# An attention and mixture-of-experts block on 8 cores: the first loads issued from three engines' queues, and the order lists rearranged

## The diff under test

Three kinds of transfer leave SyncE's list. The scale's weights (CA, 256 KB) and the first two x tiles (256 KB) are issued by ScalarE ahead of its table load; x of chunks 1 to 3 (three times 512 KB) by GpSimd ahead of its list. All other loads stay on SyncE, in a new order. The lists of TensorE, ScalarE, VectorE and GpSimd are rearranged: at the start `wmean 0` and `proj 0 0` move forward and `wmean 1` back, and in the later stages neighbours change places. The diff shows the first lines of each list; the rest of each holds the same stages as before.

```diff
 LOADS = [
-    ("ident",), ("CA",), ("wqkv", 0), ("x", 0, 0), ("x", 0, 1), ("wqkv", 1), ("SA",), ("angles", 0), ("x", 1),
-    ("b1",), ("wo",), ("mask",), ("x", 2), ("x", 3), ("wgt",), ("bgt",), ("wga",), ("angles", 1), ("angles", 2),
-    ("modB",), ("angles", 3), ("weights", 0), ("weights", 1), ("weights", 2), ("weights", 3), ("weights", 4),
...
+    ("ident",), ("wqkv", 0), ("x", 0, 1), ("wqkv", 1), ("SA",), ("mask",), ("angles", 0), ("b1",),
+    ("angles", 1), ("bgt",), ("wgt",), ("angles", 2), ("wga",), ("angles", 3), ("wo",),
+    ("modB",), ("weights", 0), ("b2",), ("weights", 1), ("weights", 2), ("weights", 3), ("weights", 4),
...
 PE_ORDER = [
-    ("XT", 0, 0), ("wmean", 0), ("XT", 0, 1), ("wmean", 1), ("proj", 0, 0), ("proj", 0, 1), ("proj", 0, 2),
-    ("wbias",), ("XT", 1), ("XT", 2), ("proj", 1, 0), ("XT", 3), ("proj", 1, 1), ("proj", 1, 2), ("proj", 2, 0),
...
+    ("wmean", 0), ("XT", 0, 0), ("proj", 0, 0), ("XT", 0, 1), ("wmean", 1), ("wbias",), ("proj", 0, 1),
+    ("proj", 0, 2), ("XT", 1), ("XT", 2), ("proj", 1, 0), ("proj", 1, 1), ("XT", 3), ("proj", 1, 2),
...
 ACT_ORDER = [
-    ("XT", 0, 0), ("XT", 0, 1), ("root", 0), ("proj", 0, 0), ("root", 1), ("proj", 0, 1), ("proj", 0, 2),
-    ("wbias",), ("XT", 1), ("proj", 1, 0), ("XT", 2), ("root", 2), ("XT", 3), ("proj", 1, 1), ("proj", 1, 2),
...
+    ("XT", 0, 0), ("XT", 0, 1), ("root", 0), ("proj", 0, 0), ("wbias",), ("proj", 0, 1), ("root", 1),
+    ("proj", 0, 2), ("XT", 1), ("root", 2), ("XT", 2), ("proj", 1, 0), ("proj", 1, 1), ("proj", 1, 2),
...
 DVE_ORDER = [
-    ("stats", 0), ("wc", 0), ("silu",), ("wc", 1), ("SA",), ("scales", 0), ("stats", 1), ("srow",),
-    ("scales", 1), ("consts",), ("stats", 2), ("queries", 0), ("ropeQ", 0), ("scales", 2), ("queries", 1),
...
+    ("wc", 0), ("stats", 0), ("SA",), ("scales", 0), ("wc", 1), ("stats", 1), ("silu",), ("scales", 1),
+    ("consts",), ("stats", 2), ("queries", 0), ("ropeQ", 0), ("scales", 2), ("queries", 1), ("stats", 3),
...
 POOL_ORDER = [
-    ("ropeK", 0), ("ropeK", 1), ("ropeK", 2), ("wo",), ("ropeK", 3), ("own", 0), ("own", 1), ("own", 2),
-    ("split", 0), ("own", 3), ("split", 1), ("split", 2), ("split", 3), ("split", 4), ("split", 5),
...
+    ("ropeK", 0), ("ropeK", 1), ("ropeK", 2), ("wo",), ("ropeK", 3), ("own", 0), ("own", 1), ("split", 0),
+    ("split", 1), ("own", 2), ("own", 3), ("split", 2), ("split", 3), ("split", 4), ("split", 5), ("split", 6),
...
                 for kind, *where in LOADS:
                     if kind == "ident":
                         sp.dma_start(ident_sb[:], io["ident"]).then_inc(l_ident, 16)
-                    elif kind == "CA":
-                        load_modulation(CA, l_ca)
...
             @block.scalar
             def _(act):
+                act.dma_start(wmodA_raw[:, MOD_A[CA] * KD:(MOD_A[CA] + 1) * KD, :], io["wmodA"][MOD_A[CA]]).then_inc(l_ca, 16)
+                act.dma_start(x_tok[:, 0, 0:2], io["x"][0][:, 0:2]).then_inc(l_x0[0], 16)
                 act.preload_act_table_set("natural_log_exp_and_others")
...
+                for c in range(1, CHUNKS):
+                    pool.dma_start(x_tok[:, c], io["x"][c]).then_inc(l_xtok[c], 16)
                 for kind, *where in POOL_ORDER:
```

More of the change, by code:

```diff
@@ L93 @@
 LOADS = [
-    ("ident",), ("CA",), ("wqkv", 0), ("x", 0, 0), ("x", 0, 1), ("wqkv", 1), ("SA",), ("angles", 0), ("x", 1),
-    ("b1",), ("wo",), ("mask",), ("x", 2), ("x", 3), ("wgt",), ("bgt",), ("wga",), ("angles", 1), ("angles", 2),
-    ("modB",), ("angles", 3), ("weights", 0), ("weights", 1), ("weights", 2), ("weights", 3), ("weights", 4),
-    ("b2",), ("weights", 5), ("weights", 6), ("weights", 7), ("weights", 8), ("gates",), ("weights", 9),
-    ("rows", 0), ("weights", 10), ("rows", 1), ("weights", 11), ("weights", 12), ("rows", 2), ("rows", 3),
+    ("ident",), ("wqkv", 0), ("x", 0, 1), ("wqkv", 1), ("SA",), ("mask",), ("angles", 0), ("b1",),
@@ L99 @@
+    ("angles", 1), ("bgt",), ("wgt",), ("angles", 2), ("wga",), ("angles", 3), ("wo",),
+    ("modB",), ("weights", 0), ("b2",), ("weights", 1), ("weights", 2), ("weights", 3), ("weights", 4),
+    ("weights", 5), ("weights", 6), ("weights", 7), ("weights", 8), ("gates",), ("weights", 9), ("rows", 0),
+    ("rows", 1), ("weights", 10), ("rows", 2), ("weights", 11), ("rows", 3), ("weights", 12),
 ]
 PE_ORDER = [
-    ("XT", 0, 0), ("wmean", 0), ("XT", 0, 1), ("wmean", 1), ("proj", 0, 0), ("proj", 0, 1), ("proj", 0, 2),
@@ L120 @@
-    ("gT",), ("down", 19), ("up", 21), ("up", 22), ("down", 20), ("down", 21), ("up", 23), ("up", 24),
-    ("down", 22), ("up", 25), ("down", 23),
+    ("wmean", 0), ("XT", 0, 0), ("proj", 0, 0), ("XT", 0, 1), ("wmean", 1), ("wbias",), ("proj", 0, 1),
+    ("proj", 0, 2), ("XT", 1), ("XT", 2), ("proj", 1, 0), ("proj", 1, 1), ("XT", 3), ("proj", 1, 2),
+    ("proj", 2, 0), ("proj", 2, 1), ("KT", 0), ("QT", 0), ("proj", 2, 2), ("S", 0, 0, 0), ("garow",),
[11 rows of a table added]
+    ("down", 1), ("up", 4), ("up", 5), ("up", 6), ("down", 2), ("up", 7), ("down", 3), ("LNT", 3), ("down", 4),
@@ new lines @@
+    ("down", 5), ("down", 6), ("up", 8), ("up", 9), ("down", 7), ("up", 10), ("up", 11), ("up", 12),
+    ("down", 8), ("down", 9), ("up", 13), ("down", 10), ("up", 14), ("down", 11), ("down", 12), ("up", 15),
+    ("logits",), ("down", 13), ("up", 16), ("down", 14), ("up", 17), ("down", 15), ("up", 18), ("up", 19),
+    ("up", 20), ("down", 16), ("down", 17), ("down", 18), ("up", 21), ("up", 22), ("gT",), ("down", 19),
+    ("down", 20), ("up", 23), ("down", 21), ("up", 24), ("down", 22), ("up", 25), ("down", 23),
@@ L122 @@
 ]
 ACT_ORDER = [
-    ("XT", 0, 0), ("XT", 0, 1), ("root", 0), ("proj", 0, 0), ("root", 1), ("proj", 0, 1), ("proj", 0, 2),
-    ("wbias",), ("XT", 1), ("proj", 1, 0), ("XT", 2), ("root", 2), ("XT", 3), ("proj", 1, 1), ("proj", 1, 2),
[7 rows of a table removed]
-    ("LNT", 2), ("T", 3, 7), ("O", 3), ("x1T", 2), ("hidden", 2), ("hidden", 3), ("hidden", 4), ("hidden", 5),
-    ("hidden", 6), ("LNT", 3), ("hidden", 7), ("hidden", 8), ("hidden", 9), ("hidden", 10), ("x1T", 3),
-    ("hidden", 11), ("hidden", 12), ("hidden", 13), ("hidden", 14), ("hidden", 15), ("hidden", 16),
@@ L137 @@
-    ("hidden", 17), ("hidden", 18), ("gexp",), ("hidden", 19), ("hidden", 20), ("hidden", 21), ("hidden", 22),
-    ("hidden", 23), ("hidden", 24), ("hidden", 25),
+    ("XT", 0, 0), ("XT", 0, 1), ("root", 0), ("proj", 0, 0), ("wbias",), ("proj", 0, 1), ("root", 1),
+    ("proj", 0, 2), ("XT", 1), ("root", 2), ("XT", 2), ("proj", 1, 0), ("proj", 1, 1), ("proj", 1, 2),
+    ("XT", 3), ("proj", 2, 0), ("proj", 2, 1), ("KT", 0), ("root", 3), ("QT", 0), ("proj", 2, 2), ("garow",),
[6 rows of a table added]
+    ("LNT", 2), ("T", 3, 7), ("x1T", 2), ("O", 3), ("hidden", 2), ("hidden", 3), ("hidden", 4), ("hidden", 5),
@@ L139 @@
+    ("hidden", 6), ("LNT", 3), ("hidden", 7), ("hidden", 8), ("hidden", 9), ("hidden", 10), ("hidden", 11),
+    ("hidden", 12), ("hidden", 13), ("x1T", 3), ("hidden", 14), ("hidden", 15), ("hidden", 16), ("hidden", 17),
+    ("hidden", 18), ("hidden", 19), ("gexp",), ("hidden", 20), ("hidden", 21), ("hidden", 22), ("hidden", 23),
+    ("hidden", 24), ("hidden", 25),
 ]
 DVE_ORDER = [
-    ("stats", 0), ("wc", 0), ("silu",), ("wc", 1), ("SA",), ("scales", 0), ("stats", 1), ("srow",),
-    ("scales", 1), ("consts",), ("stats", 2), ("queries", 0), ("ropeQ", 0), ("scales", 2), ("queries", 1),
[7 rows of a table removed]
@@ L151 @@
[L151 to L155, removed]
@@ L156 @@
-    ("hidden", 21), ("gb",), ("hidden", 22), ("split", 9), ("hidden", 23), ("evict", 0, 0), ("hidden", 24),
-    ("evict", 0, 1), ("split", 10), ("hidden", 25),
+    ("wc", 0), ("stats", 0), ("SA",), ("scales", 0), ("wc", 1), ("stats", 1), ("silu",), ("scales", 1),
+    ("consts",), ("stats", 2), ("queries", 0), ("ropeQ", 0), ("scales", 2), ("queries", 1), ("stats", 3),
[7 rows of a table added]
+    ("split", 3), ("hidden", 0), ("hidden", 1), ("low", 2), ("O", 3), ("hidden", 2), ("Y", 3), ("hidden", 3),
+    ("norm", 3), ("hidden", 4), ("hidden", 5), ("hidden", 6), ("low", 3), ("hidden", 7), ("hidden", 8),
@@ L158 @@
+    ("hidden", 9), ("hidden", 10), ("hidden", 11), ("gb",), ("hidden", 12), ("hidden", 13), ("split", 4),
+    ("hidden", 14), ("split", 5), ("hidden", 15), ("split", 6), ("split", 7), ("hidden", 16), ("hidden", 17),
+    ("hidden", 18), ("most",), ("shares",), ("hidden", 19), ("gates",), ("gT",), ("hidden", 20), ("hidden", 21),
+    ("split", 8), ("split", 9), ("hidden", 22), ("hidden", 23), ("evict", 0, 0), ("hidden", 24),
+    ("evict", 0, 1), ("hidden", 25), ("split", 10),
 ]
 POOL_ORDER = [
-    ("ropeK", 0), ("ropeK", 1), ("ropeK", 2), ("wo",), ("ropeK", 3), ("own", 0), ("own", 1), ("own", 2),
@@ L162 @@
-    ("split", 0), ("own", 3), ("split", 1), ("split", 2), ("split", 3), ("split", 4), ("split", 5),
-    ("split", 6), ("split", 7), ("split", 8), ("split", 9), ("split", 10),
```

(3 more changed lines are left out.)

## The program it belongs to

```python
mod = (silu(c) @ wmod).reshape(B, 6, 1, -1)
sa, ca, ga, sb, cb, gb = (mod[:, n] for n in range(6))     # shift, scale and gate, twice
ga, gb = clamped(ga), clamped(gb)                          # sign kept, size at least 0.25
h = layernorm(x) * (1 + ca) + sa
k, v, q = rope(h @ Wk.T), h @ Wv.T, rope(einsum('btd,hkd->bhtk', h, Wq))
x = x + ga * (causal_softmax(q @ k.T * HS**-0.5) @ v) @ Wo.T
h = layernorm(x) * (1 + cb) + sb
e = gelu(einsum('td,edf->etf', h, W1) + b1)
x = x + gb * einsum('te,etd->td', gate(h), einsum('etf,efd->etd', e, W2) + b2)
```

## Where the time went without the edit

| | before |
|---|---|
| median of 3 runs | 270.5 us |
| profiled execution, its own time | 271.38 us |
| span of the slowest core in the profile | 269.8 us |
| spans of the 8 cores | 268.2 to 269.8 us |
| granted TensorE clock, as a share of full speed | 0.997 to 1.000 |
| TensorE matmul busy | 262.3 us (97%) |
| VectorE busy | 179.6 us (67%) |
| ScalarE busy | 137.1 us (51%) |
| GpSimd busy | 134.9 us (50%) |
| TensorE's share of the chain that ended last | 90% |
| DMA's share of that chain | 3% |

### Profiler output for the unedited kernel

The page is one execution under the profiler, slowest core; times in us unless marked ns, Lnnn a source line. Parts: engine busy times, 40 slices in busy tenths (PEclk is TensorE's granted clock), DMA queues, the critical chain, the costliest instruction groups (busy, mean ns, idle before and its releaser), DMA issues.

```text
span 269.8 us, 3930 instructions; the slowest of 8 cores (268.2 to 269.8 us)
## 1 busy us (share of the span) xinstructions
PE 262.3 (97%) x1359; PEld 222.6 (82%) x1359; DVE 179.6 (67%) x413; ACT 137.1 (51%) x261; POOL 134.9 (50%) x106
## 2 busy tenths in 40 slices
PE   8799999999999999999999999999999999999994
PEld 8677677888898999888888888888888888888884
DVE  2698988998645555695568548647737846855754
ACT  2246346566796576673535354544444444445350
POOL 0007962934034204735348747765855854883800
PEclk9999999999999999999999999999999999999999
DMA  5995000041121300422719358232242223222002
GB/s 124 268 305 183 0 0 1 2 157 29 53 78 25 134 0 2 157 81 86 160 67 240 142 133 173 63 109 78 77 155 80 78 88 148 80 78 78 2 0 78
DMA packets 10515, 25.58 MB, mean 95 GB/s; under 512 B 2656, under 2 KB 3072, under 8 KB 10496
## 3 DMA queue, kind: packets, MB, share of 16 engines
q1 hardware_dynamic: 10496, 25.34, 31.4%
HBM read 24.79 MB, written 0.54 MB: 94 GB/s over the span
## 4 chain that ended last, share of the span: by engine, by line
PE 90%; DMA 3%; DVE 2%; ACT 1%; issue 1%; SPq 1%; DVEq 0%; ACTq 0%
PE bank L467 11%; PE bank L468 11%; PE bank L495 11%; PE bank L469 11%; PE bank L496 11%; PE bank L497 11%; PE bank L649 6%; PE bank L584 6%; PE bank L634 3%; DMA w_q<-wqT_dram 3%; PE bank L616 2%; PE bank L618 2%; PE bank L617 2%; PE bank L445 1%; PE bank L568 1%
## 5 line engine op out<-in xcount | busy, mean ns | idle before, releaser
L1078 DVE TENSOR_TENSOR h_lo<-g_sb,h_hi 128x512 fp32r<-128x512 f32 (+1 forms) x72 | 68.2, 952 | 58.8 <-ACT h_hi L800 58.5
L797 ACT ACTIVATE g_sb<-bank,b_cols 128x512 f32<-128x512 f32 (+1 forms) x72 | 46.3, 643 | 85.4 <-PE bank L469 85.1
L1262 POOL TENSOR_TENSOR w_lo<-w_raw,w_hi 128x512 fp32r<-128x512 f32 x32 | 41.5, 1298 | 89.3 <-DVE w_hi L1088 89.3
L495 PE MATMUL bank<-h_hi,w_hi 128*128 128x512 f32 (+1 forms) x152 | 54.4, 358 | 0.0
L496 PE MATMUL bank<-h_hi,w_lo 128*128 128x512 f32 (+1 forms) x152 | 54.0, 356 | 0.0
L497 PE MATMUL bank<-h_lo,w_hi 128*128 128x512 f32 (+1 forms) x152 | 54.0, 355 | 0.0
L467 PE MATMUL bank<-h_hi,w_hi 128*128 128x512 f32 (+1 forms) x144 | 53.5, 372 | 0.0
L468 PE MATMUL bank<-h_lo,w_hi 128*128 128x512 f32 (+1 forms) x144 | 52.7, 366 | 0.0
L469 PE MATMUL bank<-h_hi,w_lo 128*128 128x512 f32 (+1 forms) x144 | 52.6, 365 | 0.0
L1263 POOL TENSOR_TENSOR w_lo<-w_raw,w_hi 128x512 fp32r<-128x512 f32 x32 | 47.4, 1481 | 0.0
L800 ACT ACTIVATE h_hi<-bank,b_cols 128x512 fp32r<-128x512 f32 (+1 forms) x72 | 45.9, 637 | 0.0
(11 more groups left out here) (177 smaller groups left out, 332.1 us busy)
## 6 DMA issues: line engine op xcount, KB each, us to landing
w_raw<-w_dram SPq DMA_DIRECT2D x32, 512.0 KB, 3.4
g_rows<-gates_scratch SPq DMA_DIRECT2D x8, 256.0 KB, 5.6
x_tok<-x_dram SPq DMA_DIRECT2D x3, 512.0 KB, 10.1
angles<-angles_dram SPq DMA_DIRECT2D x4, 256.0 KB, 7.1
wmodB_raw<-wmodB_dram SPq DMA_DIRECT2D x1, 768.0 KB, 7.7
wmodA_raw<-wmodA_dram SPq DMA_DIRECT2D x2, 256.0 KB, 6.2
x_tok<-x_dram SPq DMA_DIRECT2D x2, 256.0 KB, 5.4
w_kv<-wkvT_dram SPq DMA_DIRECT2D x1, 256.0 KB, 4.9
```

The costliest lines, as they stand in the source:

```text
L495: nc.tensor.matmul(y, hi, h_hi[:, ring, tokens], start=(f == 0), stop=False)
L797: nc.scalar.activation(g_sb[:, u % G_RING, tokens], source, ACT.Gelu_apprx_tanh, bias=bias).then_inc(act_g, 1)
L1078: nc.vector.tensor_tensor(h_lo[:, u % H_RING, tokens], g_sb[:, u % G_RING, tokens], h_hi[:, u % H_RING, tokens].bitcast(F32), ALU.subtract ...
L1262: nc.gpsimd.tensor_tensor(w1_lo[:, slot], w1_raw[:, raw], w1_hi[:, slot].bitcast(F32), ALU.subtract)
```

## Forecast, written ahead of the run

TensorE was taken to bound the kernel. Of 1.9 us of waiting at the start 0.4 would stay; less some loss behind, a gain of 1.2 us, to 269.3; predicted 269.4 us, range 268.2 to 271.0.

## Measured

New time over old: 1.0163, so slower.

The kernel with the change takes 275.4 us, the median of 4 runs (274.11 to 275.8), against 270.64 us before (4 runs, 270.47 to 271.06): the ratio is 1.0163, with a 95% interval of 1.0143 to 1.0183. It is slower by 4.8 us, where 269.4 us was forecast.

A forecast was written before the change was run, and what follows sets the result against it.

The forecast's parts named there:

- TensorE bounds the kernel and only the first 13 us can be won: Whole span: TensorE's own waits total under 4 us; later list moves can win almost nothing, only lose by a new wait.
- the new order would bring 1.2 us: At the start: w_kv's mean first, first projection ahead of the second mean, starting near 10.1 us; gain 1.2 us.
- The 1.7 us wait for w_q that was to be filled: TensorE's wait before the second weight mean, until w_q lands at 11.75 us; the projection fills it with about 1 us.
- 0.4 us of waiting was counted: At the start under the new order: 0.4 us of waiting left of 1.9 us.
- it let the centring begin as the mean ends: At the start: mean ends near 9.2 us, centring takes 0.87 us, first projection starts near 10.1 us.
- w_kv would be there by 8.1 us and w_q before 12: Early loads: w_kv there by 8.1 us; w_q, issued one or two places earlier, has until nearly 12 us.
- the way to the other side: Early loads: sharing delays w_kv or the scale's weights by 3 us, giving 271.8 us; chance of slower by over 0.3%: 0.21.
- The early rate: First 10 us: transfers move only 50 to 355 GB/s, and 2 MB-scale x and ScalarE loads now run beside w_kv.

## Review

### Why the prediction was wrong

**The main cause.** The 1.5 MB of x that GpSimd asks for from 1.3 us on come in beside the weights that SyncE asks for, and push them back, so that TensorE starts its work late on every core. With x of chunks 1 to 3 put back on SyncE alone, everything else of the change kept, the kernel took 270.66 us, ratio 1.0008 (0.998 to 1.0036); with it the ratio is 1.0163 (1.0143 to 1.0183). With one chunk of the three on GpSimd it was 1.0075, and with all three issued by ScalarE in place of GpSimd 1.0191 (1.011 to 1.0272). So it is the bytes and not the engine that issues them. In the first 10.1 us SyncE's queue moved 0.44 to 0.58 MB on the 8 cores with x on GpSimd, and 1.30 to 1.64 MB with x put back. From no chunk to three, w_q's landing went from 7.2 to 12.1 us after its issue (medians of the 8 cores): 4.9 us for 1.5 MB, or about 0.32 MB/us by this estimate, which is about the rate of all transfers together in those slices (255 to 339 GB/s between 2.25 and 9.0 us). So w_q came later by about the time that the bytes of x take at that rate. The Trainium skill, "DMA: Bandwidth & Descriptors", section "Issuing engines are not separate DMA queues", says that transfers started by these engines "will ultimately run on the same 16 DMA engines and interleave with each other". The traces agree: w_q lands after 13.0 us with x from GpSimd and 12.4 us with x from ScalarE, each on the slowest core.

**That TensorE bounds the kernel and only the first 13 us can be won.** This held in the main, and the loss was at the start too, though it reached to 22 us: on the slowest core the turning of x of chunk 1 starts 3.4 us later, and the experts' matmuls start and end 3.4 us later.

**That the new order would bring 1.2 us.** This step failed. With the new lists alone, and all transfers as before, TensorE ran the start almost as forecast (mean of w_kv at 8.15 us, first projection at 10.32, no wait for a transfer), and the kernel took 270.31 us, ratio 0.9992 (0.998 to 1.0004). The 1.7 us wait for w_q that was to be filled stood on the slowest core of one execution; the seven others had 0.2 us of it or none. In its place the new lists bring small waits of their own: 0.7 us before the projection and 0.4 us twice behind, 1.5 us where 0.4 us of waiting was counted; the old ones had 0.6 and 0.3 us. The sum had small slips as well, none of which changes the sign: it took the waits as 1.9 us, where the list has 1.7, 0.6 and 0.3; it let the centring begin as the mean ends, where 0.34 us lay between them before; and it came to 269.3 us, where 269.4 was forecast.

**That w_kv would be there by 8.1 us and w_q before 12.** This is the step that turned the sign. They came at 9.8 and 15.6 us. The forecast named this as the way to the other side, a delay of w_kv or the scale's weights by 3 us that would end at 271.8 us, which lay outside its own range; it gave it too little weight and too small a price. The size was right for w_kv, which took 3.2 us longer to land, and its mean started only 1.2 us later (9.80 against 8.60 us). What the price left out is the transfers behind w_kv in SyncE's list, w_q and the shift's weights: for them the forecast counted no delay. w_q took 4.8 us longer to land, and the shift's weights kept VectorE until 16.61 us. On the slowest core TensorE waited three times instead of once: 1.9, 1.2 and 1.0 us. The scale's weights, on ScalarE, did land early, 3.5 us after their issue.

**What the forecast left out.** A run's own time less the span of its slowest core was 1.50 to 1.60 us before; it is 2.10 to 2.20 us after. With ScalarE's two transfers alone it was 1.75 to 1.86 us. This 0.6 us lies outside the rows that the forecast was built from. The rest of the 4.8 us is in the spans: over all cores and runs the median span was 271.6 us after and 268.5 us before, and the slowest core's span was 272.0 to 273.6 us in the four runs after, and 268.4 to 269.8 us in 28 of 32 runs of the kernel before (270.1 to 271.2 us in the other four). In two of the four runs after, the slowest core had a mean granted clock of 0.993, so a part of its 273.5 and 273.6 us is the clock, for which the forecast had no term.

**The early rate.** The forecast read the low rate of the first 10 us as a warning. In fact more queues raised it: the median core took in 1.74 MB in 10.1 us before, 1.99 MB with ScalarE's two transfers alone, and 2.10 MB with x on GpSimd too. The last step was no help, since the bytes that came were not the ones waited for.

### What to carry to other kernels

In this kernel a load moved to another engine's queue was no longer behind the loads ahead of it in the list but beside them. So price such a move by what it delays, its bytes at the rate of all transfers together (here 1.5 MB and 4.9 us), and look at the last transfer of the first queue that anything early waits for, not only at the first. Holding such a load back does not repair this by itself: with x issued only once w_q had landed the kernel took 277.64 us, as x was then what came late (TensorE stood for chunk 1 until 20.51 us). And a wait read on the slowest core of one execution is a gain only if most cores have it.

### What the runs showed of the hardware

- A wait of TensorE can cost more than itself. With one chunk of x on GpSimd, the core that stood for 2.7 us had a granted clock of 0.50, the 1.2 GHz level, from 12 to 16 us and 0.72 up to 20 us; eight matmuls of a projection took 3.75 us there and 1.96 us at full clock in the kernel after. With the transfers moved and the old lists all 8 cores of the profiled execution had mean clocks of 0.987 to 0.994, and the time was 2.4 us above the change. The length of the one wait does not settle it: another core with one chunk on GpSimd stood 1.9 us before the mean of w_kv, and its clock was 0.50 from 12 to 16 us; the slowest core of the kernel after stood 1.9 us there too, and its clock stayed at 1.00. The Trainium skill, "TensorE: Matmul & The Clock Gate", section "Part 1: The HAM clock gate", says that the clock is throttled unless activity releases it; on the core that stood for 2.7 us the rows agree, 0.50 after the wait and 1.00 from 20 us on.
- The time outside the span grew with what was issued on other queues than SyncE's: 1.50 to 1.60 us with none, 1.75 to 1.86 us with two transfers on ScalarE, 1.77 to 1.96 us with these and one on GpSimd, 2.07 to 2.27 us with these and three on GpSimd, 1.96 to 2.10 us with five on ScalarE and none on GpSimd. What is done in that time no row shows.
- GpSimd issued three transfers of 512 KB in 1.77 us and ScalarE in 1.41 us, and they landed about alike: the medians of the 8 cores are 10.2 us with GpSimd and 10.5 us with ScalarE.
